# The split of the edge geometry into bf16 parts in the edge stage's loop instead of the node update stage

**Profile.** The page is one execution under the profiler, slowest core; times in us unless marked ns, Lnnn a source line. Parts: engine busy times, 40 slices in busy tenths (PEclk is TensorE's granted clock), DMA queues, the critical chain, the costliest instruction groups (busy, mean ns, idle before and its releaser), DMA issues. The chain is left out here.

```text
span 3881.0 us, 82920 instructions
## 1 busy us (share of the span) xinstructions
PE 3400.1 (88%) x23281; PEld 2102.0 (54%) x23281; DVE 1849.1 (48%) x5399; ACT 1551.2 (40%) x3571; POOL 1798.4 (46%) x1815
## 2 busy tenths in 40 slices
PE   3799999993764999999699999689999879999998
PEld 1566666662552565655455555455555545555554
DVE  6466666665653444444344444344444332353222
ACT  2455555551243454544245454344443331131122
POOL 0454555540034777775677777377777500000000
PEclk8899999996987999999799999899999989999999
DMA  3566666656756455554567666466666454532133
GB/s 104 140 174 171 176 184 177 182 150 140 227 179 203 117 129 129 131 127 98 152 173 182 170 180 172 104 170 154 155 160 156 115 175 174 179 143 99 65 111 121
DMA packets 673811, 586.55 MB, mean 151 GB/s; under 512 B 379103, under 2 KB 527621, under 8 KB 672901
## 3 DMA queue, kind: packets, MB, share of 16 engines
q1 hardware_dynamic: 579886, 377.56, 34.4%
q0 software_dynamic: 77008, 200.24, 19.4%
q10 hardware_dynamic: 16768, 6.91, 0.7%
HBM read 471.65 MB, written 112.79 MB: 151 GB/s over the span
## 5 line engine op out<-in xcount | busy, mean ns | idle before, releaser
L1982 POOL DMA_INDIRECT l_y<-s_lrows,l_src x1332 | 1316.6, 988 | 440.0 <-issue 375.6
L2975 PE MATMUL ps<-nl_adj,nl_table 126*128 126x504 bf16 (+1 forms) x3150 | 632.6, 357 | 2.3 <-DVE nl_table L3210 2.3
L742 POOL DMA_INDIRECT em_gs<-s_rows,em_idx x400 | 390.5, 976 | 359.1 <-DMA em_idx<-in_sd 247.0
L2019 PE MATMUL ps<-ident,l_y 128*128 128x128 f32 x2700 | 407.1, 283 | 164.2 <-DVE l_y L2366 73.2
L2975 PEld LDWEIGHTS ps<-nl_adj,nl_table 126*128 126x128 bf16 x3150 | 302.1, 96 | 299.6 <-issue 6.5
L2235 ACT ACTIVATE aw_yT<-ps 128x512 f32<-128x512 f32 x675 | 387.4, 596 | 189.5 <-PE ps L2019 181.5
L2019 PEld LDWEIGHTS ps<-ident,l_y 128*128 128x128 f32 x2700 | 299.7, 142 | 290.8 <-issue 150.5
L2059 PE MATMUL ps<-l_y,aw_pT 128*63 128x277 f32 x2700 | 372.4, 412 | 1.7 <-ACT aw_pT L2249 1.7
L2401 DVE COPY aw_axd<-ps 128x252 f32<-128x252 f32 x225 | 94.7, 421 | 552.1 <-PE ps L2076 545.1
L2043 PE MATMUL ps<-aw_yT,aw_qt 128*63 128x384 f32 x1800 | 332.1, 491 | 0.0
L2366 DVE TENSOR_TENSOR l_y<-l_y 128x768 f32<-128x768 f32 x225 | 214.1, 952 | 175.1 <-DMA l_y<-s_lrows,l_src 141.1
(11 more groups left out here) (375 smaller groups left out, 5747.1 us busy)
## 6 DMA issues: line engine op xcount, KB each, us to landing
nl_adj<-s_adj SPq DMA_DIRECT2D x20, 3100.8 KB
aw_geoS<-s_geoS SPq DMA_DIRECT2D x450, 94.5 KB
nl_adj<-s_adj SPq DMA_DIRECT2D x15, 2325.6 KB
ws_msg<-s_msg SPq DMA_DIRECT2D x75, 384.0 KB, 3.9
aw_qt<-s_qt SPq DMA_DIRECT2D x225, 126.0 KB
s_msg<-em_msg SPq DMA_DIRECT2D x100, 256.0 KB, 2.9
l_y<-s_lrows,l_src POOLq DMA_INDIRECT x1350
s_adj<-em_adj SPq DMA_DIRECT2D x75, 258.4 KB
```

What stands on the lines that cost most here:

```text
L742: pool.indirect_dma_start(out=gs[:, u, j, :], out_offset=None, in_=d["rows0"], in_offset=bass.IndirectOffsetOnAxis(ap=idx[:, u, 2 * j:2 * ...
L1982: pool.indirect_dma_start(out=y[:, u, j, 0:W], out_offset=None, in_=table, in_offset=bass.IndirectOffsetOnAxis(ap=src[:, u, j:j + 1], axis ...
L2019: m = nc.tensor.transpose(k.ps[:, FEATURES[n], q * 128:(q + 1) * 128], y[:, u, j, what * D:(what + 1) * D], k.ident[:, :])
L2975: m = nc.tensor.matmul(k.ps[:, bank(i, p), 0:cols * WN], source[:, p, q, b, :], adj[:, a % 2, 0:cols, b * WN:(b + 1) * WN], start=b == 0 a ...
```

**Timings so far.**

| what | us |
|---|---|
| median of 3 runs | 3893.93 (3884.31 to 3898.76) |
| the profiled execution | 3882.82, span 3881.0 |
| TensorE busy | 3400.1 (88%) |
| VectorE busy | 1849.1 (48%) |
| ScalarE busy | 1551.2 (40%) |
| GpSimd busy | 1798.4 (46%) |
| granted TensorE clock, mean | 0.947 of full speed |

**Reference program.**

```
# layer 0
scale = silu(silu(edge_attr @ fc1 + b1) @ fc2 + b2) @ fc3 + b3
msg = silu(x_src @ W_node * scale + edge_sh @ W_sh)
a = silu(alpha_in @ aW1 + ab1); a = silu(a @ aW2 + ab2); a = a @ aW3 + ab3
agg = segment_sum(msg * softmax(a, axis=0).mean(axis=1), dst)
out = layer_norm(node_features + agg @ W_out)
# layer 1, three times
edge_features = concat([h[dst], h[src] * dir_w, dir_w, lower_adj_feat])
edge_attr = edge_features @ W_ee + b_ee
e = edge_attr @ We + be
alpha = (q[dst] * (k[src] + e)).sum(-1) / sqrt(128)
```

**Patch.** The geometry split leaves `node_features` and enters the first 16 of the 24 loop iterations of `edge_messages`, as one piece of 126 rows by 536 columns per iteration. The two casts are ScalarE's now, the two subtractions VectorE's. There is one input buffer and one buffer of parts. SyncE loads the piece at the head of its iteration and stores six copies at its end; every engine's loop becomes two loops, one with the piece and one without. In `node_features` the query buffers `geo`, `rest` and `part` go from 4 to 5.

```diff
@@ edge_messages @@
+    pieces, step = 16, EW // GQ // 16
+        edge = sb("edge", [GK * GQ, step])
+        edge_part = sb("edge_part", [GK * GQ, 3, step], BF16)
...
-            with eng.Fori(0, NC // U - 1) as i:
+            with eng.Fori(0, pieces) as i:
+                for u in range(1, U):
+                    turn(U * i + u, u, i, i, piece=i)
+                turn(U * i + U, 0, i + 1, i, piece=i)
+            with eng.Fori(pieces, NC // U - 1) as i:
                 for u in range(1, U):
                     turn(U * i + u, u, i, i)
...
+            def load_piece(i):
+                sp.dma_start(edge[:, :], d["geoT"].rearrange("f (q c) -> (f q) c", q=GQ)[:, bass.ds(step * i, step)]).then_inc(edge_in, 16)
+
+            def store_piece(i):
+                sp.wait_ge(edge_low, i + 1)
+                sp.sem_inc(edge_seen, 1)
+                for n, t in enumerate(GEO_PARTS):
+                    sp.dma_start(d["geoS"][n * GK:(n + 1) * GK, :].rearrange("f (q c) -> (f q) c", q=GQ)[:, bass.ds(step * i, step)],
+                                 edge_part[:, t, :]).then_inc(edge_out, 16)
...
+            def high(i):
+                act.wait_ge(edge_in, i * 16 + 16)
+                act.sem_inc(hop["act"], 1)
+                act.wait_ge(edge_out, i * (16 * PAIRS) + 16 * PAIRS)
+                nc.scalar.activation(edge_part[:, 0, :], edge[:, :], ACT.Copy).then_inc(edge_high, 1)
+
+            def middle(i):
+                act.wait_ge(edge_rest, i + 1)
+                nc.scalar.activation(edge_part[:, 1, :], edge[:, :], ACT.Copy).then_inc(edge_middle, 1)
...
                     message(c - 1, (u - 1) % U, i if u else i - 1)
+                    if piece is not None and u == 1:
+                        high(piece)
+                    if piece is not None and u == 3:
+                        middle(piece)
...
+            def rest_of(i):
+                dve.wait_ge(edge_high, i + 1)
+                nc.vector.tensor_tensor(edge[:, :], edge[:, :], edge_part[:, 0, :], ALU.subtract).then_inc(edge_rest, 1)
+
+            def lowest(i):
+                dve.wait_ge(edge_middle, i + 1)
+                nc.vector.tensor_tensor(edge_part[:, 2, :], edge[:, :], edge_part[:, 1, :], ALU.subtract).then_inc(edge_low, 1)
...
                     finish(c - 1, (u - 1) % U)
+                    if piece is not None and u == 2:
+                        rest_of(piece)
+                    if piece is not None and u == 0:
+                        lowest(piece)
@@ node_features @@
-    pieces, U = 4, 4
-    grows, step = GK * GQ, EW // GQ // pieces
+    U = 5
...
-            for n in range(pieces):
-                sp.dma_start(edges[:, n, :], view(d["geoT"])[:, n * step:(n + 1) * step]).then_inc(edges_in[n], 16)
...
-                if 1 <= i <= pieces:
-                    store_edges(i - 1)
...
-                nc.gpsimd.tensor_copy(epart[:, n % 2, 0, :], edges[:, n, :]).then_inc(edge_hi, 1)
-                nc.gpsimd.tensor_copy(epart[:, n % 2, 1, :], edges[:, n, :]).then_inc(edge_mid, 1)
...
-                nc.vector.tensor_tensor(edges[:, n, :], edges[:, n, :], epart[:, n % 2, 0, :], ALU.subtract).then_inc(edge_rest, 1)
-                nc.vector.tensor_tensor(epart[:, n % 2, 2, :], edges[:, n, :], epart[:, n % 2, 1, :], ALU.subtract).then_inc(edge_lo, 1)
```

More of the change, by code:

```diff
@@ L613, in edge_messages @@
         adj = sb("adj", [BM, NWI, 2 * KB, WN], BF16)
+        edge = sb("edge", [GK * GQ, step])
+        edge_part = sb("edge_part", [GK * GQ, 3, step], BF16)
+        edge_in, edge_out, edge_seen = sem("edge_in"), sem("edge_out"), sem("edge_seen")
+        edge_high, edge_rest, edge_middle, edge_low = (sem(f"edge_{n}") for n in ("high", "rest", "middle", "low"))
         sd_in = sem("sd_in")
@@ L692, in body, with turns_of @@
                         load_window(0, v)
-                with sp.Fori(0, NC // U - 1) as i:
+                def turns_of(i, piece=False):
+                    if piece:
+                        load_piece(i)
                     for u in range(U):
@@ L708, in body @@
                                 store_window(i, v)
+                    if piece:
+                        store_piece(i)
+                with sp.Fori(0, pieces) as i:
+                    turns_of(i, piece=True)
+                with sp.Fori(pieces, NC // U - 1) as i:
+                    turns_of(i)
                 for u in range(U):
@@ L715, in body @@
                     sp.wait_ge(msg_out[u], 16 * (NC // 2 + 1))
+                sp.wait_ge(edge_out, 16 * PAIRS * (pieces + 1))
             k.clear_old(sp)
@@ L721, in _ @@
                 sp.sem_inc(s, 16)
+            sp.sem_inc(edge_out, 16 * PAIRS)
             both(sp, body)
@@ L817, in body, with turn @@
             def body(fast):
-                def turn(c, u, i, g, last=False):
+                def turn(c, u, i, g, last=False, piece=None):
                     begin(c, u, i, fast)
@@ L1314, in node_features @@
         part = sb("part", [GK, U, 3, WC * V, H, HN], BF16)
-        edges = sb("edges", [grows, pieces, step])
-        epart = sb("epart", [grows, 2, 3, step], BF16)
         w_in, out_in, mixed, mixed_c = sem("w_in"), sem("out_in"), sem("mixed"), sem("mixed_c")
@@ L1321, in node_features @@
         hi_ok, mid_ok = sem("hi_ok"), sem("mid_ok")
-        edges_in = [sem(f"edges_in{n}") for n in range(pieces)]
-        rows_out, qt_out, geo_out = ([sem(f"{n}{u}") for u in range(2)] for n in ("rows_out", "qt_out", "geo_out"))
+        rows_out, qt_out = ([sem(f"{n}{u}") for u in range(2)] for n in ("rows_out", "qt_out"))
         qs_out = [sem(f"qs_out{u}") for u in range(U)]
-        edge_hi, edge_rest, edge_mid, edge_lo = (sem(n) for n in ("edge_hi", "edge_rest", "edge_mid", "edge_lo"))
         norm = Steps(sem("norm"), ["SUM", "NEG", "CEN", "REC", "Y", "RES", "SUM2", "NEG2", "CEN2", "REC2", "H"])
@@ L1339, in three @@
             return k.ps[0:BM, bank, :].rearrange("m (j f) -> m j f", f=D)[:, 0:n, :]
-        def view(ap):
-            return ap.rearrange("f (q c) -> (f q) c", q=GQ)
         @block.sync
@@ L1377, in _ @@
                 sp.wait_ge(qt_out[u], 16 * len(range(u, NWC, 2)))
-                sp.wait_ge(geo_out[u], 16 * PAIRS * len(range(u, pieces, 2)))
             for u in range(U):
@@ L1383, in _ @@
         def _(pool):
[L1384 to L1387, removed]
-                nc.gpsimd.tensor_copy(epart[:, n % 2, 0, :], edges[:, n, :]).then_inc(edge_hi, 1)
-            def edge_middle(n):
-                pool.wait_ge(edge_rest, n + 1)
-                nc.gpsimd.tensor_copy(epart[:, n % 2, 1, :], edges[:, n, :]).then_inc(edge_mid, 1)
             def high(c):
@@ L1402, in middle @@
                 nc.gpsimd.tensor_copy(part[:, c % U, 1, :, :, :], rest[:, c % U, :, :, :]).then_inc(mid_ok, 1)
-            edge_high(0)
-            edge_high(1)
             for i in range(NG_ + 1):
@@ L1408, in _ @@
                     middle(c)
-                if i < pieces:
-                    edge_middle(i)
                 for c in chunks[i] if i < NG_ else ():
                     high(c)
-                if 2 <= i + 1 < pieces:
-                    edge_high(i + 1)
             with pool.If(pool.value_load(k.fits[0:1, 0:1], min_val=0, max_val=1) == 1):
@@ L1615, in lowest @@
                                         ).then_inc(lo_ok, 1)
-            def edge_rest_of(n):
-                dve.wait_ge(edge_hi, n + 1)
-                nc.vector.tensor_tensor(edges[:, n, :], edges[:, n, :], epart[:, n % 2, 0, :], ALU.subtract).then_inc(edge_rest, 1)
[L1621 to L1624, removed]
-                nc.vector.tensor_tensor(epart[:, n % 2, 2, :], edges[:, n, :], epart[:, n % 2, 1, :], ALU.subtract).then_inc(edge_lo, 1)
             first_index(k, first_src)
@@ L1642, in _ @@
                     rest_of(c)
-                if i < pieces:
-                    edge_rest_of(i)
                 for c in chunks[i - 1] if i else ():
                     lowest(c)
-                if i < pieces:
-                    edge_lowest(i)
             dve.wait_ge(lo_ok, NWC)
```

**Effect.** The edit cost 0.77% of the run time.

The changed kernel is slower: 3916.64 us (median of 10 runs, 3905.71 to 3925.74) against 3883.89 us before (10 runs, 3871.93 to 3898.76), a ratio of 1.0077 with a 95% interval of 1.0057 to 1.0096. The profiled executions have spans of 3927.2 and 3881.0 us.

The account below looks back on a forecast made before the run. TensorE was taken to bound the edge stage, and a chain through VectorE the node stage, where no engine is full. From 3893.9 us, minus 37 in the node stage, plus 6 in the edge stage: about 3863 us, range 3838 to 3888.

Parts of the forecast that it names:

- The gain in the node stage: Node stage: removing the geometry's subtractions, casts and stores from the chain through VectorE saves about 37 us.
- The three terms: Node stage: 20 us of VectorE subtractions, 9 us of its waits, 8 us at the end behind the store queue.
- TensorE does 30 to 34 us in 50: Node stage: no engine is full, VectorE does 34 us at most, and engines hand over to each other in order.
- The added work: Edge loop, 16 iterations: two ScalarE copies and two VectorE subtractions, 2.6 us each iteration, 42 us if all exposed, mostly hidden.
- The 6 us for all that the edge stage would lose: Edge stage: some ScalarE waits for the piece's load and former stores, plus the second loop's start, add 6 us.
- TensorE sets the pace: Edge stage: TensorE is busy 97 to 98 us in 100, VectorE 67 to 69, ScalarE 55 to 57.
- The way to the other side: Edge stage: ScalarE's store waits, 16 times 4 us, plus 20 us exposed work, 84 us, outweigh 37; slower had chance 0.07.
- 20 us of exposed work: Edge stage, in the losing case: 20 us of the added copies and subtractions not hidden, part of the 84 us.
- some 6 us of issuing: Edge stage, in the losing case: the former piece's six stores take this long to issue in a 7.5 us turn.

**Why the prediction was wrong.**

**Main cause.** The change made the kernel slower, 3916.64 us against 3883.89, because it gave SyncE seven more transfers to issue per iteration of the edge loop, a load and six stores, and SyncE issues its transfers one after another. The next message store went out 3.7 to 5.3 us after its message was done, where it had been 0.2 us, and the loads behind it were late with it. The edge stage lost 86.8 us (739.1 to 825.9), twice what the node stage gained. With the same work and the same bytes, but two buffers and the seven transfers issued by GpSimd, that stage took 755.1 us, so about 71 of the 86.8 us are SyncE's, and the whole kernel took 3849.48 us, 0.9917 of the kernel before. Two buffers with SyncE issuing took 3936.09 us, so the buffers are not what helped. With SyncE issuing the seven transfers at 3% of the bytes, and neither the added work nor the gain in the node stage, the kernel took 3968.83 us, 1.0220 of the kernel before.

**The size.** The forecast was 37 us less in the node stage and 6 us more in the edge stage, 31 us less in all. Measured were 42.7 us less and 86.8 us more in the profiled executions, and 32.7 us more in the medians. The time before that it started from, 3893.9 us from 3 runs, was also 10 us above the 3883.89 us of 10 runs, which does not change this.

**The gain in the node stage: right in size.** It was put at 37 us, from 20 us of VectorE's subtractions, 9 us of its waits and 8 us behind the stores at the end. It measured 42.7 us (163.7 to 121.0). The three terms were not tried one by one. Other things moved too: the queries' casts on GpSimd became shorter (1779 to 1102 ns) once the large casts and stores were gone from their side, and the query buffers went from 4 to 5 in the same change, which was not run alone. The forecast's reading that TensorE does 30 to 34 us in 50 in this stage left out its last stretch, 1150 to 1200 us, with 24.98.

**The added work: right.** The copies and subtractions were put at 2.6 us per iteration and as mostly hidden in ScalarE's waits for TensorE. They measured 0.63 to 0.65 and 0.71 us each. Alone, on a buffer that needs no transfer, they left the time at 3878.92 us, 0.9982 of the kernel before.

**The 6 us for all that the edge stage would lose: wrong.** This is the step that failed; the stage lost 86.8 us. The 6 us counted waits of ScalarE for the piece and the start of a second loop, and put at nothing what seven more transfers do to the loads that SyncE issues behind them. The premise behind it was "TensorE sets the pace", read from 97 to 98 us busy in 100, as if all other engines had slack. SyncE is not in the table of busy times. The waits of the kernel before had the hint: between 200 and 800 us of the edge stage VectorE waited 92.8 us, 33 times, for the loaded edge ends, up to 4.3 us each, and TensorE waited for VectorE right behind a long one (us in total, times, longest; then one wait of TensorE):

```profile
DVE em_pick L911 <- DMA em_ends<-s_dst: 92.8, 33, 4.3
...
451.30 0.31 PE L798 MATMUL ps<-ident,em_a 104*128 104x104 f32 x1 [0.73 <-DVE em_a L916]
```

One wait per iteration was the long one, 3.8 to 4.3 us. That load was already the last to arrive there, so SyncE's lateness went through to TensorE: with the transfers alone, 4.45 us late, VectorE waited 8.32 us and TensorE 4.8 us per iteration.

**The way to the other side: near in size, wrong in mechanism.** The forecast also named how the change could lose, with a chance of 0.07: ScalarE waiting 4 us per iteration for the former piece's stores, plus 20 us of exposed work, 84 us in all. The stage lost 86.8 us. ScalarE did wait, 66.7 us in 15 waits, for the load that is issued behind those stores. But with two buffers, which removed that wait, the kernel took 3936.09 us, 19 us more than the changed kernel's 3916.64. The wait had only been the place where SyncE's lateness showed first. In the changed kernel the long wait of VectorE for the edge ends was shorter, 1.9 to 5.1 us per iteration instead of 7.1 to 7.7 with two buffers, and the message store behind that load was late by 1.5 us in the median instead of 5.4: SyncE caught up while ScalarE and the engines behind it stood. The sum of 84 us was near by chance: the 20 us of work in it cost nothing in the median when run alone, and the six stores, put at some 6 us of issuing, took 3.2 to 4.9.

**The clock made it dearer.** In the changed kernel TensorE stood idle for 2.3 us until 462.05 us. Its granted clock was full until 462 us and 0.50, its lower level of 1.2 GHz, from 462 to 466 us; over 461 to 466 us the mean is 0.60. The same layer of 32x512 took 1.22 us there where it takes 0.69. First the stretches (us from:to, length, busy and count of TensorE, its weight loads, VectorE, ScalarE, GpSimd, then granted clock, DMA share, GB/s), then the wait and the layer in the changed kernel, then the layer before the change:

```profile
457.00:461.00 4.00, 2.75 (x17) 1.10 (x15) 0.94 (x5) 1.74 (x3) 3.09 (x4) 1.00 0.78 243
461.00:466.00 5.00, 3.95 (x19) 3.07 (x19) 4.93 (x20) 1.76 (x4) 3.78 (x5) 0.60 0.48 129
```

```profile
462.05 0.43 PE L828 MATMUL ps<-ident,em_a 104*128 104x104 f32 x1 [2.31 <-DVE em_a L960]
...
463.79 1.22 PE L794 MATMUL ps<-em_feat,em_fc 32*128 32x512 f32 x1
```

```profile
452.32 0.69 PE L764 MATMUL ps<-em_feat,em_fc 32*128 32x512 f32 x1
```

The Trainium skill ("TensorE: Matmul & The Clock Gate", Part 1) has the clock at 1.2 GHz after idling and at 2.4 GHz after sustained work. The rows agree in kind, 1.00 before the wait and 0.60 on average behind it, or 0.50 in the first 4 us from 462 us on. Over the whole edge stage TensorE's waits for VectorE and ScalarE grew from 19.7 to 69.9 us, 50 of the 86.8 us that were lost. With the transfers alone a lateness of 3.7 to 4.6 us per iteration cost 6.6 us of the stage per iteration (106.1 / 16). That the clock is the rest in either case is argued from these rows and not isolated.

Still open is whether SyncE could carry the stores at other places of its stream. It had idle time there: in the kernel before it waited 55.7 us for messages between 200 and 560 us, up to 4.2 us at a time. A kernel that spread the stores over the iteration took 3945.08 us, but it had a new 4.8 us wait of SyncE for the stores' landing in each iteration, so it does not answer this.

**What to carry to other kernels.**

Before work with its own loads and stores is moved into a loop that runs at full pace, look at the engine that issues the transfers as at any other in-order engine: compare the moment at which a store could go out with the moment at which it does, and find the load that lands last. If a compute engine already waits for a load once per iteration, and the engine that waits is waited for by the one that sets the pace, then transfers put ahead of that load (here 0.5 to 0.8 us from one to the next) make it later and are paid for; idle time that the issuing engine has elsewhere in the iteration does not help them. And a wait that appears at the moved work may be only where another's lateness shows first: remove it alone, and see whether the time falls or the wait just moves.

**What the runs showed of the hardware.**

- Here the issue time on SyncE counted for more than the bytes. Six stores of 131.9 KB took 3.1 to 4.9 us to issue, six of 3% of the size 2.9 to 3.8 us, and where VectorE waited long for the load of edge ends behind them, it had it 4.0 to 4.1 us after the issue in the median, in either case and before the change (3.6 to 4.9 us in these three kernels).
- The added traffic did little harm: with the transfers on GpSimd's queue the edge stage took 16 us more than before, work included, the stretch of 500 to 600 us moved 201 GB/s at a DMA share of 0.67, against 178 GB/s and 0.63 before, and TensorE stayed at 97.75 us busy at full clock. It was not free for every transfer: in that kernel 7 of 25 such loads of edge ends took 5.6 to 6.0 us. The Trainium skill ("DMA: Bandwidth & Descriptors", Rules for kernel authors) says that spreading transfers over issuing engines does not add bandwidth and "only saves sequencer issue time". The runs agree on the saving and show what it can be worth: 67 us between 3916.64 and 3849.48. No run here tests the bandwidth.
- GpSimd issued plain transfers about as fast as SyncE, six in 3.21 us.
